# A graph layer on one core: spans of 192 nodes in place of spans of 160

### What is the reference?

```python
h = x @ Wn.T + bn
e = edge_attr @ We.T + be
xj = h[src]
a = leaky_relu(sum((xj + e) * attn, axis=-1), 0.01)
m = segment_max(a, dst, N)
a = exp(a - m[dst])
a = a / (segment_sum(a, dst, N)[dst] + 1e-16)
out = relu(segment_sum(xj * a[:, None], dst, N))
y = x + out
return (y - mean(y)) / sqrt(var(y) + 1e-5)
```

### Which lines change?

A span has 192 nodes, so there are 261 spans, with one gather, 128 scores, one M, two matrix products (four instructions) and one copy each. The tables of spans, the rings G (60 slots for 64) and AT (768 columns for 640) and the sets of marks (10 spans for 12) follow. The softmax takes ten batches for twelve. For the groups of tiles whose square falls at or after the last tile, the variance and the base of the power are computed right after the square, ahead of the wait for the power of the group before.

```diff
-SPAN = 160
+SPAN = 192
 NS = (N + SPAN - 1) // SPAN
...
-TB, TR = 3, 108
+TB, TR = 3, 90
...
-BATCHES = [16, 16, 24, 24, 24] + [32] * 6 + [17]
+BATCHES = [16, 16, 24, 24, 24] + [32] * 4 + [29]
...
-EVEN = slice(5, 11)
+EVEN = slice(5, 9)
 AHEAD, SCORED_BEFORE = 26, 17
 
-RG = 64
-RA = 640
+RG = 60
+RA = 768
 MR = 8
...
-ZERO_STEPS = 16
+ZERO_STEPS = RG // 4
 ZERO_BLOCKS = RG * KC // ZERO_STEPS
...
-LOW, MT, MS = 16, 15, 12
+LOW, MT, MS = 16, 15, 10
 HS, HT = SPAN // LOW, P // LOW
...
                     if t in SQUARE_AT:
                         group_square(SQUARE_AT.index(t))
+                        if t >= NT:
+                            group_variance(SQUARE_AT.index(t))
+                            group_base(SQUARE_AT.index(t))
                     if t in OFFSET_AT:
                         group_offset(OFFSET_AT.index(t))
                     if 0 <= t - 2 < NT:
                         statistics(t - 2)
-                    if t in SQUARE_AT:
+                    if t in SQUARE_AT and t < NT:
                         group_variance(SQUARE_AT.index(t))
                     if t in SCALED["dve"]:
                         apply(SCALED["dve"][t])
-                    if t - 1 in SQUARE_AT:
+                    if t - 1 in SQUARE_AT and t - 1 < NT:
                         group_base(SQUARE_AT.index(t - 1))
```

### What did one profiled run look like?

How to read it: one execution, slowest core, us unless ns; L and a number is a source line. 1 busy time by engine, 2 the same in 40 slices (tenths; PEclk the granted TensorE clock), 3 DMA queues, 4 the chain that set the end, 5 groups by cost and what they waited for, 6 DMA issues and landing times.

```text
span 638.3 us, 12981 instructions
## 1 busy us (share of the span) xinstructions
PE 595.6 (93%) x3418; PEld 535.8 (84%) x3418; DVE 579.4 (91%) x2491; ACT 501.2 (79%) x1144; POOL 439.3 (69%) x404
## 2 busy tenths in 40 slices
PE   4989599799999999999999999999999999999990
PEld 3778498689889888899899999999999999999990
DVE  6998799689999999998998999999999999888872
ACT  5722155589889898998999989989998999898781
POOL 5778777887887788788788877767877731125342
PEclk9555599899999999999999999999999999999996
DMA  8998462277777777878777787788777775659633
GB/s 265 317 351 238 126 210 63 77 221 234 239 247 242 227 237 235 254 244 256 221 247 243 238 258 239 239 245 255 231 242 235 248 221 192 187 187 313 230 132 122
DMA packets 127952, 143.73 MB, mean 225 GB/s; under 512 B 13958, under 2 KB 116492, under 8 KB 127878
## 3 DMA queue, kind: packets, MB, share of 16 engines
q1 hardware_dynamic: 111558, 116.34, 56.9%
q0 software_dynamic: 15488, 26.19, 14.3%
q10 hardware_dynamic: 832, 0.35, 0.2%
HBM read 106.57 MB, written 51.63 MB: 248 GB/s over the span
## 4 chain that ended last, share of the span: by engine, by line
PE 67%; POOL 13%; DVE 10%; issue 7%; ACT 1%; POOLq 0%; ACTq 0%
PE R L1112 42%; PE A L1102 21%; POOL G L774 10%; DVE X L1491 2%; DVE junk L1210 2%; PE pC L1062 2%; DVE stats L1497 2%; POOL rstd L799 2%; DVE M L1455 1%; PE A L976 1%; DVE iota_f L1216 0%; PE R L1011 0%; ACT G L869 0%; PE R L984 0%; POOLq L774 0%
## 5 line engine op out<-in xcount | busy, mean ns | idle before, releaser
L1112 PE MATMUL R<-WT,AT 128*128 128x256 f32 x1564 | 402.4, 385 | 5.5 <-ACT AT L926 5.2
L774 POOL DMA_INDIRECT G<-in_x,srcidx x313 | 329.7, 1053 | 94.8 <-issue 80.5
L1112 PEld LDWEIGHTS R<-WT,AT 128*128 128x128 f32 x1564 | 276.1, 191 | 36.0 <-ACT AT L926 10.3
L1102 PE MATMUL A<-M,G 128*128 128x160 f32 x1252 | 222.6, 301 | 1.0 <-DVE M L1455 1.0
L1102 PEld LDWEIGHTS A<-M,G 128*128 128x128 f32 x1252 | 205.3, 191 | 17.3 <-DVE M L1455 1.1
L941 ACT ACTIVATE X<-X,nmr,rstd 128x256 f32<-128x256 f32 x359 | 210.8, 588 | 11.3 <-DVE nmr L1532 11.3
L935 ACT ACTIVATE R<-bn_all,has_col 128x256 f32<-128x256 f32 x391 | 187.1, 479 | 24.0 <-DVE X L1491 23.0
L1491 DVE SCALAR_TENSOR_TENSOR X<-R,X 128x256 f32<-128x256 f32 x391 | 160.7, 411 | 19.5 <-PE R L1112 17.5
L926 ACT COPY AT<-A 128x320 f32<-128x320 f32 x313 | 131.9, 421 | 46.3 <-PE A L1102 32.8
L1497 DVE BATCH_NORM_STATS2 stats<-X 128x6 f32<-128x256 f32 x391 | 160.9, 412 | 0.0
L799 POOL TENSOR_TENSOR rstd<-var_e,power 128x16 f32<-128x16 f32 (+3 forms) x31 | 76.7, 2473 | 81.1 <-DVE var_e L1526 80.7
(11 more groups left out here) (159 smaller groups left out, 277.6 us busy)
## 6 DMA issues: line engine op xcount, KB each, us to landing
X<-in_x SPq DMA_DIRECT2D x97, 512.0 KB, 5.0
out<-X SPq DMA_DIRECT2D x97, 512.0 KB, 3.7
X<-in_edge_attr SPq DMA_DIRECT2D x21, 320.0 KB, 7.4
ea_own<-in_edge_attr SPq DMA_DIRECT2D x18, 320.0 KB, 5.4
G<-in_x,srcidx POOLq DMA_INDIRECT x313, 4.1
X<-in_L_gnn_Wn SPq DMA_DIRECT2D x1, 256.0 KB
X<-in_x SPq DMA_DIRECT2D x1, 256.0 KB
out<-X SPq DMA_DIRECT2D x1, 256.0 KB, 3.3
```

What stands on the lines that cost most here:

```text
L774: pool.indirect_dma_start(G[:, g % RG, :], None, x, bass.IndirectOffsetOnAxis(ap=srcidx[:, g:g + 1], axis=0), bounds_check=N - 1, oob_is_e ...
L1102: mm = pe.matmul(A[g % 2][:, c * SPAN:(c + 1) * SPAN], G[:, g % RG, c * P:(c + 1) * P], M[:, g % MR, :], start=True, stop=True)
L1112: mm = pe.matmul(projected(t), AT[:, c, at:at + P], WT[:, c, :], start=False, stop=(c == KC - 1), skip_group_check=True)
```

### How fast was the old version?

| | us |
|---|---|
| time, median of 3 runs (639.62 to 640.71) | 640.32 |
| the profiled execution | 640.0 |
| its span in the profile | 638.3 |
| busy: TensorE / its weight loads | 595.6 / 535.8 |
| busy: VectorE / ScalarE / GpSimd | 579.4 / 501.2 / 439.3 |

### Did it help?

The kernel now needs 1.7% less time.

The kernel takes 629.60 us (629.0 to 629.96, 4 runs) against 640.52 us for the kernel before, measured beside it: a ratio of 0.9829, with an interval of [0.9816, 0.9841], or 10.9 us less. The profiled execution's span is 628.2 us against 638.3.

What follows compares the result with a forecast made beforehand. The prediction took TensorE as the bound; savings of 0.9, 3.0 and an estimated 1 us on TensorE and about 0.8 us at the end summed to 5.7 us, giving 634.5 us, with a range of 629.5 to 638.8 us.

Steps and rivals of the forecast that it cites:

- TensorE as the bound, and its own savings: Main loop: TensorE is busy for all of 400 to 500 us, so work off other engines pays only where it waits.
- marking matmuls: TensorE, 23 later groups of tiles: two of twelve marking matmuls go in each, 46 at 0.065 us, saving 3.0 us.
- aggregates: TensorE, fixed costs: 52 aggregates less at about 0.017 us each, saving 0.9 us.
- transposes of two batches: TensorE, softmax: the three transposes of two batches go, saving an estimated 1 us.
- The aggregate runs at the rate of its columns: TensorE's aggregate: time goes by columns already, and 261 x 192 columns are as many as 313 x 160.
- The end: Last power: it starts 0.80 us late, waiting for its variance; the new order takes about 0.8 us of that.
- relief of the engines around TensorE: From 110 to 200 us: relief of VectorE may return a few tenths of the 5.3 us that TensorE lost.
- The start-up: Start of the kernel: paced by gathers whose schedule stays, it may keep some of the 5.7 us.
- The feared wider copy: Copy before the projections: longer by up to a fifth of 0.421 us, delaying TensorE 0.04 us a span; about 645 us.
- too many edges: Spans, 96 edges on average against a window of 128: one overflowing would send everything down the serial path; held unlikely.

### Why the prediction held, and where its sum was too small

The change made the kernel 10.9 us faster, where 5.8 us were forecast. The direction and the range held, but the measured time lies 0.1 us inside the fast end of the range (629.5 to 638.8 us), so that the range held by luck as much as by its working: one term of the sum was far too small. In the profiles, measured by the starts of the same matmul in both kernels (the last one of each set of marks, one for each 15 tiles), 1.9 us were gained up to the fifth set, 5.6 from there to the thirteenth, 2.3 to the 27th and 0.3 at the end. Some 4 of these 10.1 us are TensorE's own savings, 4.3 are waiting of TensorE's that went between the fifth and the thirteenth set, and most of the rest lies in the start-up.

- **TensorE as the bound, and its own savings.** The prediction said that work taken off VectorE, ScalarE and GpSimd pays only where TensorE waits for it, and that TensorE itself saves 4.9 us: 3.0 for marking matmuls, 0.9 for aggregates, 1.0 for transposes of two batches. Where TensorE waited for nothing in either kernel, 0.167 us were gained for 15 tiles, which is 3.7 us from the fifth set of marks to the 27th and about 4 for the loop. With the two matmuls of each set of marks put back alone, the same sets took 2.4 us more. This step held, a little under its sum. Two of its terms were loose: the 0.017 us for an aggregate doesn't come out of the measured starts (0.55 us against 0.54 by columns, some 0.01 us, 0.7 us in all), and the transposes had no row behind them; 15 tiles of the old kernel's steady loop with the last two transposes of a batch in them took 20.73 us against 20.30, and with the first 20.42, so that two batches are about 1 us indeed.
- **The aggregate runs at the rate of its columns.** Four matmuls of 160 columns took 0.55 us, four of 192 take 0.65 us. Fewer and wider spans thus saved little on the aggregate itself: 172 us in all before, 170 us after.
- **The end.** About 0.8 us was forecast, as the time that the last power waits for its variance. That step failed: it waits 0.83 us after the change, and 0.80 before. The power ahead of it starts 0.7 us sooner after VectorE's last add. From the last set of marks to the end of the program only 0.3 us were gained, as the last add came 0.5 us later after these marks; the move alone was not run.
- **The missed step: relief of the engines around TensorE, put at a few tenths.** It was 4.3 us between the fifth and the thirteenth set of marks, about 157 to 327 us before: 5.6 us were gained there, and 1.3 of them are TensorE's own. From 155 to 330 us ScalarE's waits for VectorE's add fell from 11.4 to 0.8 us, and the waits of TensorE's matmuls for ScalarE's copy from 1.7 us to none. The prediction took the schedule of gathers as staying, so that the pace of the start-up would stay. It stays only until about tile 57: from there the ring of 60 slots caps the gathers at the spans in use, two in three steps, where the old kernel went on at nine in ten until about tile 173. An estimate from the old trace: 0.9 x 1.31 us for gathers (start to start) and 3 us for one power in 16 steps make 1.37 us a step, as long as TensorE's 1.36. So GpSimd was full, though its busy time was 81% of the stretch. Powers started up to 4.3 us late there, and VectorE, which computes an offset from each power at a fixed place of its order, stood still for up to 2.5 us; it was busy for 97% of the stretch and had little time to catch up. After the change powers start 0.2 us after their operands from 200 us on, and no wait of TensorE shows there.
- **The main cause of the surplus is this relief of GpSimd and VectorE together; how it divides between them is open.** With 39 unused gathers and 97 unused scores put into the new kernel at once the stretch took 7.0 us more, and the kernel 634.88 us, 0.9906 of the kernel before instead of 0.9829, although the end of its program was 2.5 us shorter. For late powers speaks that slowing the schedule of gathers in the old kernel alone, with VectorE's work as it was, gained 2.0 us; so VectorE's load alone isn't all of it. The 39 gathers alone made the stretch 3.8 us longer, but by one power that was later (6.3 us) than any of the old ones there. For VectorE's load speaks that the 97 scores alone, which bring its work for 15 tiles back to the old 20.5 us, made the stretch 2.2 us longer; with 65 it was 0.4. And the old kernel lost most in the four pieces of 15 tiles in which the results of a softmax batch are turned back: in two of them, from 242 and from 305 us, VectorE waited for nothing, and with the slower schedule, its powers on time, they took 22.04 and 21.94 us against 21.65 and 21.81 (the second right after two scores had waited 2.0 us for late rows). There are four such batches in this stretch before and three after, and no run put one back, so that this part of VectorE's relief was not measured.
- **The start-up.** The prediction let it keep some of the gain. All seven kernels with spans of 192 that were run, those with work put back included, reach the fifth set of marks at 154.2 to 155.5 us, the two with spans of 160 at 157.4 and 158.0. From 70 to 157 us ScalarE's waits for VectorE's add fell from 11.6 to 3.4 us, the same relief by the look of it; no run tried it.
- **The feared wider copy.** It took 477 ns instead of 421, but TensorE's waits for it did not grow: over the whole profile its matmuls' waits for it fell from 5.2 to 2.4 us. No span had too many edges.

Why a power can be late behind gathers: the Trainium skill, "PSUM — Partial Sum Buffer", section "Engine vs sequencer instructions", says that the queues of ScalarE, VectorE and GpSimd are strictly first in, first out. The trace agrees: the operand of one power had been there for 4 us while GpSimd worked on gathers issued ahead of it. The Trainium skill, "Perfetto Trace Analysis", section "DMA Instruction — SWDGE (GPSIMD)", says that the end which the profiler shows for such a transfer is when GpSimd has written its last descriptor, and not when the data has been moved. The trace agrees here too: a gather holds GpSimd for 1.04 us and lands 3.9 us after its issue.

### What carries over to other kernels?

Add up, for each engine, what its schedule asks of it in a step, gaps of issue included, and compare it with the step of the bound: GpSimd at 81% busy was full, because 0.3 us lie between gathers. Find an instruction that stands at the same place of the loop in both kernels and measure by its starts; that splits a gain into the bound's own saving (constant in each step) and waiting that went (in some steps only), which neither totals nor busy shares do. Then look whether the steps that lost are those in which the suspected wait stands: here the old kernel lost most in steps with a batch of the softmax in them, in two of which VectorE waited for nothing and was simply busy. A short instruction that others need should not stand behind a run of transfers that nobody needs yet: one number of the schedule was worth 2.0 us in the old kernel.

### What did the runs show that was not expected?

- The granted clock was 0.50 (1.2 GHz, the lower of TensorE's levels) from 16 to 80 us in the profile before and 1.00 in the profile after, but the matmuls of the start-up took the same time in both: transposes of 128x128 took 438 and 439 ns, and the one of the first scores, at 62 us, 0.42 us in both, where that of a later batch takes 0.27 us from 160 us on. So the clock of 1.00 isn't borne out by the matmuls in this stretch, and the mean clock of 0.937 against 0.990 is no part of the gain: the runs with 65 scores added and with the marks put back had 0.51 and 0.55 in this stretch and reached the fourth set of marks at 69.1 and 69.9 us, the one with gathers and scores added had 1.00 and reached it at 70.0.
- The program's end differed by 2.5 us between kernels that differ only in the 39 gathers added on GpSimd: from the last set of marks 24.4 us in the changed kernel, 21.9 with the gathers, with SyncE's last wait for TensorE's queue at 4.6 and 2.0 us. The total hid a loss of 3.8 us in the loop.
- Added work need not cost its own length even on a busy engine: 65 scores of some 0.49 us raised VectorE's busy time by 19 us and the stretch where TensorE might have waited by 0.4 us.
